# An attention recommender with regrouped units: the six extra units at positions 5, 11, 17, 23, 29, 31, four of them without a second turn

### Which function is being tuned?

```python
embeds = emb_table[jnp.arange(F)[None, :], sx]           # 512 x 26 x 64
i1, i2 = np.triu_indices(F, k=1)                         # 325 pairs
bi = embeds[:, i1, :] * embeds[:, i2, :]
a = jax.nn.relu(jnp.einsum('bpd,da->bpa', bi, att_w_W) + att_w_b)
scores = jnp.einsum('bpa,ao->bpo', a, att_d_W) + att_d_b
w = jax.nn.softmax(scores, axis=1)
att_out = jnp.sum(w * bi, axis=1)
x = jnp.concatenate([att_out, dx], axis=-1)
...                                                      # batch norm over the 512 samples
x = jax.nn.relu(x @ w1 + b1)
x = jax.nn.relu(x @ w2 + b2)
x = jax.nn.relu(x @ w3 + b3)
out = jax.nn.sigmoid(x @ wf + bf)
```

### Which lines change?

The extra units move from positions 7, 13, 19, 25, 29, 31 to 5, 11, 17, 23, 29, 31. From the third on they are `DIRECT`: ScalarE copies their columns from `extra_t` straight to `emb_t` (`spread_direct`), they are not turned a second time on TensorE, and VectorE reads both operands of their products from SBUF, where the left one came from PSUM before. They are still staged, turned back and copied to `emb`, which the pooling reads, and the pooling now waits for that copy. A pair gets more places (S, U, B, C) for turns, turning back and staging, and the exponentials after pairs 3, 9 and 14 stand later in ScalarE's list.

```diff
-EXTRA_AT = (7, 13, 19, 25, 29, 31)
+EXTRA_AT = (5, 11, 17, 23, 29, 31)
+DIRECT = EXTRA_AT[2:]
+TURNED = tuple(v for v in range(NU) if v not in DIRECT)
...
-        TURN_AT = {1: (0, "A"), 2: (0, "P"), 3: (1, "A"), 4: (1, "P"), 5: (2, "A"), 6: (2, "P"), 7: (2, "E")}
+        TURN_AT = {1: (0, "A"), 2: (0, "P"), 3: (1, "A"), 4: (1, "U"), 5: (1, "C"), 6: (2, "T"), 7: (2, "C"), 9: (3, "C"),
+                   11: (4, "E"), 12: (4, "E"), 13: (5, "P"), 15: (6, "B"), 21: (9, "P"), 22: (10, "S"), 23: (10, "E")}
         for v in range(8, NU):
-            TURN_AT[v] = (v // 2 - 1, "P" if v in EXTRA_AT else "T")
-        TURN_AT[NU - 1] = (NPOS - 2, "E")
+            TURN_AT.setdefault(v, (v // 2 - 1, "T"))
-        UNTURN_AT = {v: (v // 2 - 1, "T") for v in EXTRA_AT}
-        UNTURN_AT[EXTRA_AT[0]], UNTURN_AT[NU - 1] = (2, "P"), (NPOS - 2, "P")
-        STAGE_AT = {v: (v // 2 - 2, "E") for v in EXTRA_AT}
-        STAGE_AT[NU - 1] = (NPOS - 2, "T")
+        UNTURN_AT = {5: (1, "B"), 11: (4, "P"), 17: (7, "T"), 23: (10, "S"), 29: (13, "T"), 31: (15, "S")}
+        STAGE_AT = {5: (1, "U"), 11: (4, "S"), 17: (6, "U"), 23: (10, "A"), 29: (12, "B"), 31: (14, "B")}
+        LATE_EXP = (3, 9, 14)
...
+            def spread_direct(v):
+                src = collected(v)
+                dst = emb_t[:, v, :, :].rearrange("p (k c) j -> p k c j", c=C)
+                nc.scalar.copy(dst[:, :, :, 0:F], src).then_inc(direct_ready, 1)
+                nc.scalar.copy(dst[:, :, :, F:FW], src[:, :, :, 0:FW - F]).then_inc(direct_ready, 1)
...
                 for v in at(TURN_AT, p, place):
-                    if UNTURN_AT.get(v) == (p, place):
-                        unturn(v)
-                    turn(v)
+                    if v in TURNED:
+                        turn(v)
...
             def products(v):
-                dve.wait_ge(emb_t_ready, (v + 1) * 2)
+                if v in DIRECT:
+                    dve.wait_ge(direct_ready, (DIRECT.index(v) + 1) * 2)
+                else:
+                    dve.wait_ge(emb_t_ready, (TURNED.index(v) + 1) * 2)
...
-                t = tr_ps[v % 2][:, :]
-                left = bass.AP(t.tensor, t.offset, [list(t.ap)[0], [Q, X], [0, NDELTA], [1, F]])
                 e = emb_t[:, v, :, :]
+                t, w = (e, FW) if v in DIRECT else (tr_ps[v % 2][:, :], Q)
+                left = bass.AP(t.tensor, t.offset, [list(t.ap)[0], [w, X], [0, NDELTA], [1, F]])
```

More of the change, by code:

```diff
@@ L166, in afm_kernel @@
         rows_back = sem("rows_back")
+        direct_ready = sem("direct_ready")
         turned = sem("turned")
@@ L336, in turn @@
                     pe.wait_ge(gathered[MAIN_AT.index(v)], 2 * H * 16)
-                if v >= 2:
+                if v - 2 in DIRECT:
+                    pe.wait_ge(rows_back, EXTRA_AT.index(v - 2) + 1)
+                elif v >= 2:
                     pe.wait_ge(prod_ready, (v - 1) * 2)
@@ L387, in pool_batch @@
                 pe.wait_ge(diag_ready, (b + 1) * 16 * C)
+                if 2 * q + 1 in DIRECT:
+                    pe.wait_ge(rows_back, EXTRA_AT.index(2 * q + 1) + 1)
                 if q == 0:
@@ L392, in pool_batch @@
                 elif q == 12:
-                    pe.wait_ge(prod_ready, NU * 2)
+                    pe.wait_ge(rows_back, len(EXTRA_AT))
                 else:
@@ L430, in at_place @@
             def at_place(p, place):
+                for v in at(UNTURN_AT, p, place):
+                    unturn(v)
                 for v in at(TURN_AT, p, place):
-                    if UNTURN_AT.get(v) == (p, place):
-                        unturn(v)
-                    turn(v)
-                for v in at(UNTURN_AT, p, place):
-                    if TURN_AT[v] != (p, place):
-                        unturn(v)
+                    if v in TURNED:
+                        turn(v)
                 for q in POOL_AT.get((p, place), ()):
@@ L459, in _ @@
                 hidden(u, 1)
+                at_place(p, "S")
                 if u > 0:
@@ L463, in _ @@
                 hidden(u, 2)
+                at_place(p, "U")
                 hidden(u + 1, 0)
@@ L468, in _ @@
                 hidden(u + 1, 1)
+                at_place(p, "B")
                 hidden(u + 1, 2)
+                at_place(p, "C")
                 scores(u)
@@ L501, in spread @@
             def spread(v):
-                act.wait_ge(turned, v + 1)
+                act.wait_ge(turned, TURNED.index(v) + 1)
                 src = tr_ps[v % 2][:, 0:X * Q].rearrange("p (x j) -> p x j", j=Q)
@@ L513, in spread_extra, with collected, stage @@
                 nc.scalar.copy(dst, src).then_inc(extra_ready, 1)
-            def stage(v):
+            def collected(v):
                 n = EXTRA_AT.index(v)
                 act.wait_ge(extra_ready, NEEDS[n] + 1)
+                s, x = divmod(n, UE)
+                return extra_t[:, s, :, 2 * x * F:2 * (x + 1) * F].rearrange("p c (k j) -> p k c j", j=F)
+            def stage(v):
+                src = collected(v)
+                n = EXTRA_AT.index(v)
                 if n > 0:
                     act.wait_ge(unturned, n)
-                s, x = divmod(n, UE)
-                src = extra_t[:, s, :, 2 * x * F:2 * (x + 1) * F].rearrange("p c (k j) -> p k c j", j=F)
                 nc.scalar.copy(extra_stage[:, :, :, 0:F], src).then_inc(staged, 1)
+            def spread_direct(v):
+                src = collected(v)
+                dst = emb_t[:, v, :, :].rearrange("p (k c) j -> p k c j", c=C)
+                nc.scalar.copy(dst[:, :, :, 0:F], src).then_inc(direct_ready, 1)
+                nc.scalar.copy(dst[:, :, :, F:FW], src[:, :, :, 0:FW - F]).then_inc(direct_ready, 1)
             def rows_again(v):
@@ L545, in at_place @@
             def at_place(p, place):
[L546 to L549, removed]
                 for v in at(UNTURN_AT, p, place):
                     rows_again(v)
+                for v in at(TURN_AT, p, place):
+                    if v in TURNED:
+                        spread(v)
+                    if v in MAIN_AT:
+                        spread_extra(v)
                 for v in at(STAGE_AT, p, place):
+                    if v in DIRECT:
+                        spread_direct(v)
                     stage(v)
@@ L571, in _ @@
                 relu(u, 0)
+                at_place(p, "S")
                 relu(u, 1)
                 at_place(p, "T")
-                if block_ended(p) is not None:
+                if p not in LATE_EXP and block_ended(p) is not None:
                     exponentials(block_ended(p))
                 relu(u, 2)
-                relu(u + 1, 0)
-                at_place(p, "P")
+                at_place(p, "U")
+                if p <= DX_PAIR:
+                    at_place(p, "P")
+                    relu(u + 1, 0)
+                else:
+                    relu(u + 1, 0)
+                    at_place(p, "P")
+                at_place(p, "B")
+                if p in LATE_EXP:
+                    exponentials(block_ended(p))
                 relu(u + 1, 1)
+                at_place(p, "C")
                 relu(u + 1, 2)
@@ L648, in products @@
             def products(v):
-                dve.wait_ge(emb_t_ready, (v + 1) * 2)
-                if v not in EXTRA_AT:
+                if v in DIRECT:
+                    dve.wait_ge(direct_ready, (DIRECT.index(v) + 1) * 2)
+                else:
+                    dve.wait_ge(emb_t_ready, (TURNED.index(v) + 1) * 2)
+                if v in MAIN_AT:
                     dve.wait_ge(extra_ready, MAIN_AT.index(v) + 1)
@@ L655, in products @@
                     dve.wait_ge(z_ready, (v - PROD_RING + 1) * NR)
-                t = tr_ps[v % 2][:, :]
-                left = bass.AP(t.tensor, t.offset, [list(t.ap)[0], [Q, X], [0, NDELTA], [1, F]])
                 e = emb_t[:, v, :, :]
+                t, w = (e, FW) if v in DIRECT else (tr_ps[v % 2][:, :], Q)
+                left = bass.AP(t.tensor, t.offset, [list(t.ap)[0], [w, X], [0, NDELTA], [1, F]])
+                first = bass.AP(t.tensor, t.offset, [list(t.ap)[0], [w, X], [1, F // 2]])
                 right = bass.AP(e.tensor, e.offset + 1, [list(e.ap)[0], [FW, X], [1, NDELTA], [1, F]])
@@ L663, in products @@
                                         ALU.mult).then_inc(prod_ready, 1)
-                nc.vector.tensor_tensor(slot[:, :, NFULL:NPAIR],
-                                        t[:, 0:X * Q].rearrange("p (x j) -> p x j", j=Q)[:, :, 0:F // 2],
-                                        e[:, :, F // 2:F], ALU.mult).then_inc(prod_ready, 1)
+                nc.vector.tensor_tensor(slot[:, :, NFULL:NPAIR], first, e[:, :, F // 2:F], ALU.mult).then_inc(prod_ready, 1)
             def maxima(b):
```

### Where does the old version spend its time?

One profiled execution on the slowest core, in us unless ns is written; L12 is line 12 of the kernel. 1 busy time (PEld: TensorE's weight loads), 2 busy tenths in 40 slices (PEclk: granted clock), 3 DMA queues, 4 the chain that ended last, 5 costly groups with the idle time before them and its releaser, 6 DMA issues.

```text
span 187.0 us, 4516 instructions
## 1 busy us (share of the span) xinstructions
PE 170.9 (91%) x1868; PEld 78.2 (42%) x1868; DVE 139.4 (75%) x177; ACT 126.0 (67%) x226; POOL 99.8 (53%) x113
## 2 busy tenths in 40 slices
PE   2998678798989699999999999999999999999985
PEld 1994122224323233343334343443425343539961
DVE  4315566554999937699979699979699986989751
ACT  6912747758686678696868778686976697674144
POOL 2677777778777777777787777777700000000000
PEclk9999999999999999999999999999999999999999
DMA  1321111011101420111321011501100300000000
GB/s 19 66 34 22 30 29 27 24 32 28 30 25 28 68 47 23 28 32 25 63 48 31 22 32 28 85 23 30 31 7 8 51 4 0 2 4 0 7 0 0
DMA packets 16542, 5.10 MB, mean 27 GB/s; under 512 B 14523, under 2 KB 14858, under 8 KB 16522
## 3 DMA queue, kind: packets, MB, share of 16 engines
q0 software_dynamic: 3328, 3.41, 7.9%
q1 hardware_dynamic: 12752, 1.39, 5.7%
q10 hardware_dynamic: 442, 0.01, 0.1%
HBM read 3.77 MB, written 0.00 MB: 20 GB/s over the span
## 4 chain that ended last, share of the span: by engine, by line
PE 63%; POOL 22%; issue 8%; DVE 3%; DMA 2%; ACT 1%; SPq 0%; DVEq 0%
PE z_ps L364 30%; POOL emb L325 22%; PE s_ps L378 16%; PE g_ps L401 5%; PE tr_ps L341 4%; PE tr_ps L428 2%; DMA emb<-in_L_rec_emb_table,rows_all 1%; PE z_ps L482 1%; PE tr_ps L401 1%; DMA sx_main<-in_r_sx 1%; PE z_ps L416 1%; PE tr_ps L349 1%; PE z_ps L496 1%; DVE pooled_i L731 1%; DVE pooled L737 1%
## 5 line engine op out<-in xcount | busy, mean ns | idle before, releaser
L325 POOL DMA_INDIRECT emb<-in_L_rec_emb_table,rows_all x104 | 98.7, 949 | 35.1 <-issue 31.4
L662 DVE TENSOR_TENSOR prod<-tr_ps,emb_t 128x2496 f32<-128x2496 f32 x32 | 88.1, 2752 | 30.2 <-ACT emb_t L506 15.4
L534 ACT ACTIVATE hid<-z_ps,att_bias 128x872 f32<-128x872 f32 (+1 forms) x96 | 90.2, 990 | 26.4 <-PE z_ps L364 26.0
L364 PE MATMUL z_ps<-prod,att_w 64*64 64x436 f32 (+1 forms) x768 | 83.3, 541 | 7.9 <-DVE prod L664 6.3
L364 PEld LDWEIGHTS z_ps<-prod,att_w 64*64 64x64 f32 x768 | 23.3, 132 | 45.1 <-issue 22.0
L378 PE MATMUL s_ps<-hid,att_d_slide 128*32 128x325 f32 x512 | 41.6, 443 | 0.0
L378 PEld LDWEIGHTS s_ps<-hid,att_d_slide 128*32 128x32 f32 x512 | 13.4, 109 | 30.9 <-issue 21.1
L505 ACT COPY emb_t<-tr_ps 128x208 f32<-128x208 f32 x32 | 10.8, 337 | 20.1 <-PE tr_ps L341 20.1
L341 PE MATMUL tr_ps<-ident,emb 128*128 128x128 f32 x64 | 12.9, 296 | 1.7 <-DMA emb<-in_L_rec_emb_table,rows_all 1.7
L341 PEld LDWEIGHTS tr_ps<-ident,emb 128*128 128x128 f32 x64 | 6.5, 140 | 16.4 <-issue 12.9
L401 PE MATMUL g_ps<-att_diag,emb 128*64 128x104 f32 x192 | 11.2, 258 | 0.0
(11 more groups left out here) (92 smaller groups left out, 77.9 us busy)
## 6 DMA issues: line engine op xcount, KB each, us to landing
emb<-in_L_rec_emb_table,rows_all POOLq DMA_INDIRECT x104, 2.4
att_diag<-att_compact SPq DMA_DIRECT2D x16, 63.4 KB
w_sb<-in_L_rec_w SPq DMA_DIRECT2D x1, 128.0 KB
w_sb<-in_L_rec_w SPq DMA_DIRECT2D x1, 77.0 KB
b_sb<-in_L_rec_b SPq DMA_DIRECT2D x3, 0.5 KB
sx_main<-in_r_sx SPq DMA_DIRECT2D x2, 21.1 KB
sx_spare<-in_r_sx ACTq DMA_DIRECT2D x2, 4.9 KB
att_w<-in_L_rec_att_w_W SPq DMA_DIRECT2D x2, 16.0 KB
```

Source lines behind the costliest of these rows:

```text
L325: nc.gpsimd.indirect_dma_start(emb[:, 2 * v + kk, h, :], None, table.rearrange("f v d -> (f v) d"), bass.IndirectOffsetOnAxis(ap=rows_all[ ...
L364: mm = nc.tensor.matmul(z_ps[kk * A:(kk + 1) * A, 2 * (n % 2) + h, 0:width], att_w2[rows, :], cols[rows, kk, lo:lo + width], start=True, s ...
L534: nc.scalar.activation(hid[:, u % HID_RING, :, lo:lo + width], z_ps[:, 2 * (n % 2):2 * (n % 2) + 2, 0:width], ACT.Relu, bias=att_bias[:, : ...
L662: nc.vector.tensor_tensor(slot[:, :, 0:NFULL].rearrange("p x (s i) -> p x s i", i=F), left, right, ALU.mult).then_inc(prod_ready, 1)
```

### How fast was the old version?

| what | value |
|---|---|
| time, median of 3 runs | 188.71 us (188.52 to 189.59) |
| the profiled execution: its time, its span | 188.76 us, 187.0 us |
| TensorE busy | 170.9 us (91%), granted clock 1.00 throughout |
| VectorE busy | 139.4 us (75%) |
| ScalarE busy | 126.0 us (67%) |
| GpSimd busy | 99.8 us (53%); the gathers start 1.25 us apart, from 5.62 us to about 136 us |
| product of a unit on VectorE (L662, L664) | 2752 + 253 ns |
| chain that ended last | GpSimd's gathers up to 59.3 us, TensorE from 62.5 us to the tail |

### What was expected?

Gathers were taken to set the pace up to about 62 us, TensorE from there until the tail. Sum: 188.7 - 4.0 (positions) - 1.6 (second turns) + 0.3 (VectorE) = 183.4 us, 8 times in 10 between 181.6 and 186.2 us.

### What happened to the run time?

Change in run time: -1.1%.

The changed kernel takes 186.17 us (185.98 to 187.99, four runs), the kernel before 188.62 us in the same comparison: the ratio on record is 0.9889 with a 95% interval of 0.9865 to 0.9913 (it is not the quotient of the two medians, which is 0.987). The gain is 2.45 us by the medians; the prediction's sum was for 5.3 us. The profiled execution took 186.07 us, its span is 184.2 us (188.76 and 187.0 before).

What follows compares the result with a forecast made beforehand.

Steps and rivals of the forecast that it cites:

- the positions: Up to about 62 us: new positions fill TensorE's gaps; 4.55 us idle should go, 0.5 us new waiting, leaving 4.0 us.
- four second turns left out: In the part TensorE fills: eight transposes of about 0.2 us go, 1.6 us.
- 0.3 us for VectorE: Near the end VectorE is nearly full, 14.82 of 15 us, and may not follow all the gain; 0.3 us given back.
- ScalarE's copies stay about the same in number, and the products should take what they take now: Where TensorE is full: ScalarE's copy count and VectorE's product times were expected about unchanged, with no term in the sum.
- the products get slower beside the gathers: Way to lose: products reading both operands from SBUF slow by a few tenths each; about 190 us, chance of slower 0.08.
- new waits for gathers: Same way to lose: new in-order places make TensorE wait at several units; about 190 us, chance of slower 0.08.
- the six idle pieces of TensorE: Idle ahead of unit 4 (1.30), later 0.68, 0.41, 0.32, 0.48 and 1.36 us; 4.55 us together should go.
- TensorE is never idle behind 62 us: Reading of the kernel before: from 62 us TensorE is never idle until the tail.
- the lead would last to the end: Units after position 5 find their rows about 5 us ahead; position 11 renews that lead before it is used up.

### Why was the prediction wrong?

The forecast was 183.4 us, from 181.6 to 186.2 us, with a gain of 5.3 us by this sum: 4.0 us from the positions, 1.6 us from four second turns left out, less 0.3 us for VectorE. The direction was right, the size twice too large: the whole change took 186.17 us against 188.62 us, just inside the slow end of the range. The two terms of the gain were nearly right (3.65 and 1.69 us measured); a loss of 2.89 us was missing.

- **Main cause of the outcome.** The new positions fill idle places of TensorE early in the kernel, and leaving out four second turns saves work; but the products of the extra units 17 and 23, which read both operands from SBUF, hold up GpSimd's gathers, and TensorE has to wait for the late rows. One gather in each of the two products took 2.40 and 2.93 us instead of 0.94 us, the gathers behind them came up to 3.45 us late, and TensorE waited 1.02, 0.42 and 1.00 us for them, 2.44 us together. With the left operand of these two products read from PSUM instead (and the waits that this needs; the values of the two units change by it, the amount of work does not), every gather took 0.94 to 1.10 us, the three waits were gone, and the kernel took 183.28 us: 2.89 us had been given back. Of these, 0.45 us stay without a place in the trace. With two more products from SBUF alone, those of units 14 and 20, it took 191.47 us: 5.3 us more than the change, and the held gathers lost 5.3 us more.
- **The step that failed.** "ScalarE's copies stay about the same in number, and the products should take what they take now": the products did keep their time (2744 against 2754 ns), and the prediction stopped there. It priced the operand's move for the engine that reads it and put its cost for GpSimd, which runs beside it, at nothing; by the run with the operand back in PSUM that cost was 2.89 us. In naming how the change might lose, it had put the danger on the wrong side: that the products get slower beside the gathers. The gathers got slower beside the products. It had also named new waits for gathers, as a matter of the new places; with the places alone TensorE has none behind 32 us.
- **The positions.** Forecast 4.0 us, as unit 5 needs no gather, fills a gap of TensorE, and the units behind it find their rows about 5 us ahead of the old schedule. With the positions alone (and the new places and later exponentials), and all turns kept, the kernel took 184.97 us: 3.65 us. That term was right within 0.4 us, and by its mechanism: of the six idle pieces of TensorE from 37 to 63 us, 4.55 us together, one of 0.37 us is left. (The prediction's reading that TensorE is never idle behind 62 us overlooked one piece of 0.37 us at 64.48; no term rests on it.) That the lead would last to the end was right too for undisturbed gathers: in that run TensorE waits for no gather behind 32 us. It was a thin lead, though: of 3.45 us of delay it hid about 1 us.
- **The second turns.** Forecast 1.6 us. From the positions alone (184.97 us) to the kernel without the four second turns and with undisturbed gathers (183.28 us) it is 1.69 us; the runs of each spread over 1.1 us, so the last digits say little, and the two also differ in where unit 31 is staged and turned back. In the timeline of the kernel before, a turn between other matmuls takes 0.37 us from its start to the next start (125.37 to 125.74 us), which makes 1.48 us for four; the kernel with the positions alone also waits 0.40 us for VectorE ahead of one turn, so the 1.69 us may hold a little waiting beside the work.
- **VectorE near the end.** 0.3 us were given back for it, since VectorE was busy for 14.82 of 15 us there before. TensorE is full from 135 to 150 us after the change too, and VectorE has 13.58 us busy. With the left operand back in PSUM, where no gather is late, VectorE has 14.54 us there and TensorE is full as well. No such loss was seen.

### What carries over to other kernels?

Before an operand of VectorE is moved from PSUM to SBUF, look at what GpSimd does at that time: in this kernel a product with two SBUF inputs held each gather that started within it until its own end, up to 2.6 us, while the product's own time showed nothing (2744 against 2754 ns). Put such instructions behind the last gather, as those of units 29 and 31 are here, or leave one operand in PSUM. And where TensorE is full, read how far ahead of their turns the gathers land: that lead is what a slower gather uses up before it costs anything. Here it was about 1 us: gathers 3.45 us late made TensorE wait 2.44 us.

### What did the runs show that was not expected?

A held gather is not slowed in part, it loses the rest of the product. There are eight cases: two in the changed kernel, four with two more products from SBUF alone, two with three turns moved one place later. In seven of them the gather lost what was left of the product at its start less 0.11 to 0.13 us, in the other 0.05 us more than that rest. The gather that was already running when the product of unit 17 began was not slowed (0.95 us), and the product did not wait for it either (2.73 us). So the loss of each gather depends on where in the product it happens to start, and no wait in the kernel ties the two: for the product of unit 17 it was 1.46 us in the changed kernel and 2.55 us with the three turns moved.

TensorE's granted clock was 0.76 of full speed on average from 18 to 25 us in the profiled execution of the changed kernel: part of that stretch at 1.2 GHz, the rest at 2.4 GHz, and a hidden round at 21.37 us took 1.49 us where 0.96 us is usual. TensorE had been idle for 0.71 and 1.19 us before, as it had been at these places in the kernel before, which shows 1.00 there; why the clock fell is open. It does not explain the outcome: another execution of the changed kernel with a granted clock of 1.00 throughout has the same span of 184.2 us, and the kernel with the left operand of units 17 and 23 in PSUM shows the same 0.76 in that stretch and was the fastest of all.
